# Reordering the first loads, weight requests and products of a two-layer recurrent block

**Profiler page.** The page is one execution under the profiler, slowest core; times in us unless marked ns, Lnnn a source line. Parts: engine busy times, 40 slices in busy tenths (PEclk is TensorE's granted clock), DMA queues, the critical chain, the costliest instruction groups (busy, mean ns, idle before and its releaser), DMA issues.

```text
span 741.3 us, 10313 instructions; the slowest of 8 cores (739.7 to 741.3 us)
## 1 busy us (share of the span) xinstructions
PE 706.4 (95%) x3809; PEld 372.0 (50%) x3852; DVE 465.9 (63%) x580; ACT 241.3 (33%) x344; POOL 123.8 (17%) x156
## 2 busy tenths in 40 slices
PE   1889999999999999999999999999999999999994
PEld 1447644456666666666665444444444444444441
DVE  6777589957777677776789496674111110566565
ACT  4766751043444234442126654412111110000000
POOL 1010101001010010100000000112134410876710
PEclk9999999999999999999999999999999999999997
DMA  8988194444783958739317933894999975356643
GB/s 237 172 222 171 30 212 85 73 114 90 195 152 95 225 117 209 144 93 217 65 51 199 334 108 78 185 168 36 138 176 149 171 149 158 86 142 156 185 113 113
DMA packets 22372, 107.71 MB, mean 145 GB/s; under 512 B 2482, under 2 KB 2610, under 8 KB 14898
## 3 DMA queue, kind: packets, MB, share of 16 engines
q0 software_dynamic: 12672, 50.34, 41.1%
q1 hardware_dynamic: 9648, 56.71, 24.5%
q10 hardware_dynamic: 4, 0.02, 0.0%
HBM read 140.61 MB, written 8.39 MB: 201 GB/s over the span
## 4 chain that ended last, share of the span: by engine, by line
PE 83%; DVEq 5%; DMA 5%; DVE 4%; issue 1%; ACT 1%; POOL 0%; ACTq 0%; SPq 0%; POOLq 0%
PE ps L380 83%; DVEq L64 5%; DVE movb L332 3%; DMA wR<-wr 3%; DMA xs<-x 2%; PE ps L290 1%; DVE mova L332 0%; DVE zt L966 0%; ACT xh L268 0%; DVE bst L245 0%; DVE ps L960 0%; POOL wR L85 0%; DVE xn L317 0%; ACT raw L400 0%; DVE bst L952 0%
## 5 line engine op out<-in xcount | busy, mean ns | idle before, releaser
L380 PE MATMUL ps<-mova,wR 128*128 128x384 bf16 (+2 forms) x1555 | 283.4, 340 | 5.2 <-DMA wR<-wr 3.0
L380 PEld LDWEIGHTS ps<-mova,wR 128*128 128x128 bf16 x1568 | 152.6, 98 | 130.3 <-issue 7.7
L380 PE MATMUL ps<-movb,wR 128*128 128x384 bf16 x768 | 127.4, 326 | 0.0
L380 PE MATMUL ps<-wo,att 128*128 128x512 bf16 x502 | 110.1, 379 | 0.5
L380 PE MATMUL ps<-wq,xn 128*128 128x512 bf16 x501 | 109.9, 379 | 0.7
L380 PEld LDWEIGHTS ps<-movb,wR 128*128 128x128 bf16 x768 | 75.1, 98 | 49.7
L380 PEld LDWEIGHTS ps<-wo,att 128*128 128x128 bf16 x512 | 50.1, 98 | 60.4
L380 PEld LDWEIGHTS ps<-wq,xn 128*128 128x128 f16 x512 | 50.0, 98 | 60.5 <-issue 0.3
L868 DVE TENSOR_TENSOR att<-sg,att 128x512 bf16<-128x512 bf16 x32 | 15.2, 475 | 96.1 <-ACT sg L866 96.1
L711 DVE TENSOR_TENSOR kv<-ps,ek 128x384 f32<-128x384 f32 x48 | 26.6, 557 | 51.4 <-PE ps L380 47.9
L952 DVE BATCH_NORM_STATS2 bst<-ps 128x6 f32<-128x512 f32 x32 | 21.4, 691 | 46.4 <-PE ps L380 46.4
(11 more groups left out here) (83 smaller groups left out, 638.9 us busy)
## 6 DMA issues: line engine op xcount, KB each, us to landing
stg<-wf SPq DMA_DIRECT2D x32, 1024.0 KB, 9.1
xs<-x SPq DMA_DIRECT2D x9, 1024.0 KB, 9.3
wR<-wk POOLq DMA_DIRECT2D x16, 512.0 KB, 11.0
wR<-wv POOLq DMA_DIRECT2D x16, 512.0 KB, 10.7
wo<-wo POOLq DMA_DIRECT2D x16, 512.0 KB, 23.7
y<-zt SPq DMA_DIRECT2D x7, 1024.0 KB, 7.2
wR<-wg POOLq DMA_DIRECT2D x12, 512.0 KB, 17.2
stg<-x POOLq DMA_DIRECT2D x6, 1024.0 KB, 9.4
```

What stands on the lines that cost most here:

```text
L380: return P.op("PE", lambda e: e.matmul(bank, w_ap, m_ap, start=first, stop=last), *tokens, signal=signal)
```

**Timings so far.**

- Time, median of 3 runs: 743.11 us (743.01 to 743.14)
- The profiled execution: 743.03 us; its span on the slowest core 741.3 us
- Spans of the 8 cores: 739.7 to 741.3 us
- TensorE products, busy: 706.4 us, 95% of the span
- VectorE, busy: 465.9 us, 63%
- ScalarE, busy: 241.3 us, 33%
- The chain that ended last: TensorE 83%, VectorE's queue 5%, transfers 5%, VectorE 4%

**Computes.**

```python
# x: (2, 4096, 2048) f32; all W*: (2048, 2048) f32
def attn(x, ...):
    prev = concat([x[:, 1:2], x[:, :-1]], axis=1)
    xx = prev - x
    xk, xv, xr, xg = (x + xx * tm for tm in (tm_k, tm_v, tm_r, tm_g))
    r = xr @ Wr.T
    k = xk @ Wk.T
    v = xv @ Wv.T
    g = sigmoid(xg @ Wg.T)
    w = exp(-exp(time_decay))
    wkv = wkv_scan(k, v, w, time_first)      # a = w*a + e^k v ; b = w*b + e^k, in order of time
    o = (sigmoid(r) * wkv * g) @ Wo.T
    return layernorm(o) * ln_g + ln_b

def ffn(x, weight, bias):                    # ternary weight: clip(round(W / mean|W|), -1, 1)
    ...
    return einsum('bsi,oi->bso', x, w_t * scale) + bias

xn = layernorm(x)
out = x + attn(xn, ...) * silu(ffn(xn, weight, bias))
```

**Modification.**

`vec` is loaded behind block 3 instead of ahead of it. Two of the four warming products that stand ahead of block 4's transposes are left out. GpSimd asks for the first weights once block 1's scale and offset are known, not once its scaled rows are written. The first half of unit 2 is asked for when unit 1 has landed, and its second half when block 5 has landed; before, both halves were asked for when block 5 had landed. Unit 3 is asked for when block 6 has landed, before when block 7 had. In the first group of r, chunks 0 to 3 are multiplied with unit 0 alone; the eight products of unit 1 for these chunks follow ahead of chunk 4. Nothing that is computed changes.

```diff
--- before.py
+++ after.py
@@ -217,8 +217,8 @@
     t_load[9] = P.dma("ACT", "xq", xq[:, :], x_d[0:129:128, :])
     load_x(1)
     load_x(2)
+    load_x(3)
     t_vec = P.dma("SP", "vec", vec[:, :], vec_d[:, :])
-    load_x(3)
     load_x(4)
     t_eps = P.op("DVE", lambda e: e.memset(eps[:, :], LN_EPS))
     t_nmag = P.op("DVE", lambda e: e.memset(nmag[:, :], -MAGIC))
@@ -232,6 +232,7 @@
     t_xn = {}
     t_xh = {}
     t_std = {}
+    t_scale = {}
     norm_of = {}
 
     def stats_part(b, quarters, n=128):
@@ -263,6 +264,7 @@
         t_nm = P.op("DVE", lambda e: e.scalar_tensor_tensor(
             nm[m][0:n, :], mv[m][0:n, 0:1], -1.0, rs[m][0:n, :], OP.mult, OP.mult), drain=True)
 
+        t_scale[b] = t_nm
         w = C // pieces
         for k in range(pieces):
             tok = P.op("ACT", lambda e, k=k: e.activation(
@@ -428,7 +430,7 @@
     place(9, 0, "DVE")
     place(9, 1, "DVE")
     norm_apply(4, pieces=2)
-    keep_warm(6, 4)
+    keep_warm(6, 2)
     transpose_block(4)
     place(2, 0, "ACT")
     t_om = P.op("DVE", lambda e: e.tensor_scalar(om[:, :], vec[:, 0:64], -1.0, 1.0, OP.mult, OP.add), t_vec)
@@ -440,18 +442,20 @@
 
 
     rslots = ("R0", "R1", "R2", "X0")
-    P.wait("POOL", t_xh[(1, 1)])
+    P.wait("POOL", t_scale[1])
     feed("wr", 0, "R0")
     feed("wr", 1, "R1")
     P.wait("SP", have[("wr", 1, 0)])
     load_x(5)
     load_x(6)
+    P.wait("POOL", have[("wr", 1, 1)])
+    feed_half("wr", 2, 0, "R2")
     P.wait("POOL", t_load[5])
-    feed("wr", 2, "R2")
+    feed_half("wr", 2, 1, "R2")
     P.wait("SP", have[("wr", 2, 0)])
     load_x(7)
     load_x(8)
-    P.wait("POOL", t_load[7])
+    P.wait("POOL", t_load[6])
     feed("wr", 3, "X0")
     P.wait("POOL", have[("wr", 3, 1)])
     feed("wr", 4, "X1")
@@ -484,7 +488,11 @@
                 place(3, 1, "DVE")
             if ic == 7:
                 place(4, 1, "DVE")
-        for j in range(4):
+        if ic == 4:
+            for i in range(4):
+                for j in (2, 3):
+                    r_mm(j, i, 0, 512, j)
+        for j in range(4 if ic >= 4 else 2):
             r_mm(j, ic, 0, 512, j)
     t_hb = P.op("DVE", lambda e: e.tensor_scalar(hb[:, :], vec[:, 96:97], -1.0, 10000.0, OP.add, OP.mult))
     norm_stats(5)
```

**After the run.** New time over old: 0.9983, so close to no change.

The changed kernel took 742.23 us (median of 20 runs) against 743.58 us of the kernel before in as many runs. The ratio is 0.9983, with an interval from 0.9976 to 0.9989: 1.3 us faster (0.0017 x 743.6; by the interval 0.8 to 1.8 us), which is within 0.2%. Two runs of each kernel took 770 us or more, with a granted clock as low as 0.89 on cores of the changed kernel; ratios and means over cores leave such disturbed runs out.

The account below looks back on a forecast made before the run. TensorE was taken to bound the kernel, its products nearly gapless after the first mix phase. Gains of 0.9, 0.3, 0.9 and 1.8 summed to 3.9 us, less 1.6 given back: 2.3, so 740.8 us, range 738.8 to 742.6.

Parts of the forecast that it names:

- Start: Ahead of the first product of r: two fewer warming products gain up to 0.9 us, vec behind block 3 gains 0.3.
- Waits of TensorE for weights: First group of r and unit 2: the 1.14 wait for unit 1 goes, gain near 0.9; the 1.81 for unit 2, 1.8.
- Given back: 1.6 us off: unit 2's second half lands near 48 to 49, needed near 46.6; block 5's normalisation due only about then.
- The rival, a TensorE that stays slow with fewer warming products: After the start, TensorE may stay slow for 20 products, 5.2 us, which with the gains gives 744.9; chance of slower 0.05.

**Why the forecast gain was nearly twice the measured one.**

The forecast was 740.8 us, 2.3 us less than before, with a range of 738.8 to 742.6. Measured were 742.23 us and a gain of 1.3 us (ratio 0.9983). Direction and range held, though the interval of the gain, 0.8 to 1.8 us, lies wholly below the forecast. Of the three outcomes, the one that occurred, within 0.2%, had been given 0.18.

**The main cause of the gain is that two warming products no longer stand ahead of block 4's transposes.** Between VectorE's last instruction of block 4's normalisation, which computes its offset, and the first mix lay 4.50 us on six cores before (4.05 and 3.75 on the other two) and 3.75 on all cores after: 0.60 us less on the mean core. What follows is nearly fixed: 27.27 us to the first product over 256 rows (blocks 5 and 6), some 685.7 us from there to the end. With only the two products left out, the span of the mean core fell by 0.43 us, with an error of 0.10; in its profiled execution the first 256-row product of the slowest core stayed where it was (55.65 against 55.64), since that core was held by weights. Together with the earlier request for the first weights, which alone changes nothing (0.9999), the kernel was at 0.9988 (-0.51 us on the mean core); with vec behind block 3 as well at 0.9985 (-0.74 us), which is the full change within its uncertainty. That the slowest core gained 1.3 us and the mean core 0.7 to 0.8 fits waits on the slowest cores, but is not shown: the interval of the former reaches down to 0.8.

Point by point:

- **Start, forecast 0.9 for the warming products and 0.3 for vec: right in kind.** The first measured 0.75 where it acts, on the mean core 0.6. The limit is that after 0.75 the first mix waits for ScalarE's copy of block 2, no longer for the last copy of block 4 behind its transposes. The second was not resolved: moved alone, vec gave 0.16 us on the mean core, with an error of 0.09.
- **Waits of TensorE for weights, forecast 0.9 for unit 1 and 1.8 for unit 2: this is the step that failed.** The forecast took the length of a wait for its price. Three runs show it. With only the requests for units 2 and 3 and the order of the first products changed, the waits for unit 1 went, those for unit 2 stayed on four cores (0.40 to 1.46 us), and the time was 1.0000 of that before. With only the first weights asked for earlier, all waits went on all cores, and it was 0.9999. With the whole start changed and units 2 and 3 asked for as before there was none either, so the wait for unit 2 went by the earlier first request, and not by the half asked for early to which the forecast gave its 1.8. In the kernel before, waits of 0.77, 1.20 and 2.07 us cost nothing, and waits of 2.59 and 2.95 us exceeded the 27.27 us of VectorE's path by 0.29 and 0.66: 0.12 us on the mean core.
- **Given back, forecast 1.6 for a late second half of unit 2 and for block 5's normalisation: the size was too small, the reason half right.** Of the 2.7 counted for both waits, 0.66 came out on the slowest core of the profile and 0.13 on the mean core, so 2.0 and 2.6 were given back. The second half was not late on any core. VectorE and ScalarE, with blocks 5 and 6, took back nearly all that weights had brought: on core 6, waits of 0.83 and 0.52 for ScalarE's scaling stand where the weight waits stood. I named the cause but counted it as a correction to a sum, where it was the bound of the whole stretch.
- **The rival, a TensorE that stays slow with fewer warming products: it occurred on one core and cost nothing.** On core 2 the granted clock read 0.50 (1.2 GHz) from 22.5 to 29 us, the six later warming products took 2.77 us instead of 1.47, and the first 256-row product still came 27.26 us behind the first mix. The 744.9 us that the prediction gives for this rival does not follow from its terms: 743.1 and 5.2, less a gain of 2.3 or 3.9, is 746.0 or 744.4.

That the sum still landed inside its range is in part luck. The start was put at 1.2 us and brought about 0.6; the weights, less what was given back, were put at 1.1 and brought 0.13 on the mean core. The 1.6 that was taken off for half a reason brought the forecast gain from 3.9 to 2.3, and hid more than half of the error.

The error was visible beforehand. VectorE's timeline shows breaks of only 0.99 and 0.49 us from the first mix through block 6's statistics, and the same stretch on the cores without a wait for weights, 27.27 against 27.93 us, would have shown that only 0.66 of the 2.95 us on the slowest core counted. The forecast rests on the slowest core alone. The Trainium skill's page Perfetto Trace Analysis (section Optimization Strategy) says to find the gaps on the engine to be sped up and what blocks it there. That led to the right waits here but not to their price: with the first weights asked for earlier and nothing else changed these gaps closed on all cores, and the time stayed at 0.9999.

The same skill's page DMA: Bandwidth & Descriptors (section Issuing engines are not separate DMA queues) says that transfers started by different engines run on the same 16 DMA engines and interleave. The traces do not contradict it, but do not show it either: with weights asked for 1.6 us earlier (13.25 against 14.89 on the mean core), block 4's offset stood at 23.05 against 23.03, although vec had moved out of block 3's way, and with vec moved alone at 22.60. The cores of one execution spread by 1 to 2 us, so these shifts are not resolved.

**What to carry to other kernels.**

A wait in the chain that ended last is worth at most its length, and nothing while another engine's path between the same two points is as long: here 2.07 us of waiting cost nothing and 2.95 us cost 0.66. Measure that path on all cores of the trace: a stretch that has the same length on cores with and without the wait is set by something else. Check the name that a row gives to a wait against what the instruction needs; three waits for weights stood under ScalarE's name.

Where two paths are nearly equal, a single part of a change can measure as nothing in the time of the slowest core (0.9994 for the warming products, 0.9999 for the request, 0.9988 for both), while the mean core shows what each brings (-0.43, -0.05 and -0.51 us). So look at the mean as well.

**What the runs showed of the hardware.**

The four warming products ran at the slow one of TensorE's two clock levels (1.2 and 2.4 GHz): they took 1.91 us on six cores before (0.48 each), the six later ones 1.47 (0.25 each). On one core the four took 1.53 us and the eight transposes behind them 0.61, so the clock rose there among them, and that core had 3.75 us from block 4's offset to the first mix, the same as with two products. The granted clock in the profile does not show this: it reads 1.00 in these stretches on all cores before. It reads 0.50 on one core after (core 2), and yet the two warming products took 1.06 us there as on the cores that read 1.00. So here the durations tell the two levels apart, and the granted clock only in part.

How early the blocks of x are ready differs between the cores of one execution by more than the whole change is worth: the first mix started between 25.97 and 28.19 in the changed kernel, and its slowest core (28.19) was later than any core of the kernel before (27.90). The first mix of the slowest core alone would have given the wrong sign for the start; the mean of the eight (26.80 against 27.38) gives the right one.
